# The last tile's low parts on VectorE instead of GpSimd, with one V copy and the other norm's output moved behind them

## The chip, the cores and the metric

One Trainium2 chip, all 8 cores. Each core takes one of the 8 sequences and runs the same program; nothing passes between cores. The metric is device time in microseconds of the slowest core. The engines are TensorE (PE in the profile, with its weight loads as PEld), VectorE (DVE), ScalarE (ACT), GpSimd (POOL) and the DMA queues of SyncE (SP). They run their own instruction streams and meet only at semaphores.

## The reference, cut to what matters

Per sequence of 512 rows by 128 columns, three residual blocks: a half-weighted feed-forward block, an attention layer, and the same feed-forward block again. The change lies in the attention layer, between its projections and its first scores:

```python
x = x + 0.5 * _L0_ffn_ref(_layernorm(x))
x = x + _L0_attn_ref(_layernorm(x))      # the change is in here
x = x + 0.5 * _L0_ffn_ref(_layernorm(x))

def _L0_attn_ref(x, ...):
    h = _rms_norm(x, norm1_w)
    q, k, v = h @ wq.T, h @ wk.T, h @ wv.T           # 16 heads of 8 columns
    q = _apply_rope(q, cos, sin, pair_swaps)
    k = _apply_rope(k, cos, sin, pair_swaps)
    scores = einsum('bhqd,bhkd->bhqk', q, k) / sqrt(D_K)   # causal
    ctx = softmax(scores) @ v
    y = x + ctx @ wo.T
    ...
```

## The kernel before

The 512 rows are four tiles of 128, in two halves of two. For each tile, TensorE projects q, k and v into one bank of PSUM (`pe_qkv`). VectorE turns q and k by the rotary tables: two products with the cos and the sin table (`dve_rope_products`, L779 and L783) and their sum into `qk` (`dve_rope_sum`, L791). ScalarE copies V out of the bank (`act_values`, L798) and then writes the rounded high parts of q and k into the wide layouts `qx` and `kx` (`act_qk_hi`, L805 and L807), in which each head has a slot of 32 columns. GpSimd computes the low parts, the rounded-off rest, into the same slots (`pool_qk_lo`, L812 for q and L813 for k, two subtractions of 128x128 elements each with both inputs in SBUF). TensorE then transposes the slots of each tile (`pe_columns`, L823), five transposes a tile: kT twice and qT for the first group of four heads, kT and qT for the second.

The engine streams are written out by hand. Around the change they stand like this.

- **VectorE.** Per half: products of both tiles, then sums of both tiles. After the second half come four subtract-and-scale instructions (`dve_layernorm`, L192, output `y`), which write the layernorm that the attention block adds to its result much later. Then it masks heads 2 and 3 of the first group out of the transposed keys into `wide` (`dve_k`, L841), and then takes row maxima of trial scores (L859).
- **ScalarE.** Per tile: V, q high, k high. Then heads 0 and 1 of `wide` (`act_k`, L835), then `qT` (`act_q`, L829), and further groups.
- **GpSimd.** Per tile the two subtractions, for all four tiles. After them it splits two weight matrices for the feed-forward part of the attention layer (`pool_weights_lo`, L688, output `iw`, two subtractions of 128x512 with both inputs in SBUF), whose result is needed at the second group of exponentials.
- **TensorE.** `pe_columns` waits per tile for the low parts (semaphore `qk_lo`, which GpSimd raises once a tile). Behind the last tile's transposes stand six matmuls on zeros (`pe_keep_clock`, L722), and then the trial scores for the maxima (`pe_max`, L850 and L852), which need `qT` from ScalarE and all four heads of `wide`, two from ScalarE and two from VectorE.

Elsewhere in the program a helper of the feed-forward block (`gated_lo`, L380) does a subtraction of 128x256 with two inputs in SBUF, for some chunks on VectorE and for others on GpSimd; a helper on GpSimd (L183, L1072) raises four small columns to a power.

Of the kernel before, what the change touches and what calls it, by code (L numbers as in the profile page):

```python
# [18 lines left out]
F32 = mybir.dt.float32  # L19
# [4 lines left out]
ALU = mybir.AluOpType  # L24
# [5 lines left out]
NT = S // P  # L30
HALVES = 2
# [3 lines left out]
NH, DK = 16, 8  # L35
# [17 lines left out]
Q_HI, Q_LO = slice(0, 2 * DK), slice(2 * DK, 3 * DK)  # L53
K_LO = slice(DK, 2 * DK)
# [493 lines left out]
def build(nc, x_in, ffn_w12, ffn_h, ffn_w3, ffn_scales, ffn_s3, attn_qkvo, attn_w13, attn_w2, attn_norms,  # L548
          tables, out):
    with ExitStack() as ctx:  # L550
        def sem(name):
            return ctx.enter_context(nc.semaphore(name))
# [4 lines left out]
        v, g = nc.vector, nc.gpsimd  # L557
# [94 lines left out]
        w3s_ready, v_zeroed = sem("w3s_ready"), sem("last_ctx_bank_zeroed")  # L652
        hn_ready, hT_hi = sem("hn_ready"), sem("hT_hi")
        rope_step, rope_done = sem("rope_step"), sem("rope_done")
        qk_hi, qk_lo = sem("qk_hi"), sem("qk_lo")
        max_hi, max_ready = sem("max_hi"), sem("max_ready")
        scores, exps, masks = sem("scores"), sem("exps"), sem("masks")
        ctx_done, ctx_read = sem("ctx_done"), sem("ctx_read")
# [128 lines left out]
        def dve_rope_sum(dve, i):  # L787
            slot = i % 2
            turned = qk[:, i].rearrange("p q d -> p (q d)")
            dve.wait_ge(rope_step, i + 1)  # L790
            v.tensor_tensor(turned, cos_part[:, slot], sin_part[:, slot], ALU.add).then_inc(rope_done, 1)  # L791

        def heads_of(i, n):
            return qk[:, i, n].rearrange("p (h d) -> p h d", d=DK)

        def act_values(act, i):
            act.wait_ge(rope_step, i + 1)
            act.activation(V[:, i, :, 0:DK], M.bank(("qkv", i))[:, 2 * D:3 * D].rearrange("p (h d) -> p h d", d=DK),  # L798
                           ACT.Copy, scale=ln[1].factor[:, i:i + 1]).then_inc(M.read["act"], 1)

        def act_qk_hi(act, i):

            twice = [P, NH, 2, DK]
            act.wait_ge(rope_done, i + 1)
            act.activation(q_cols[:, i, :, Q_HI].rearrange("p h (n d) -> p h n d", d=DK),  # L805
                           heads_of(i, 0).unsqueeze(2).to_broadcast(twice), ACT.Copy)
            act.activation(k_cols[:, i, :, 0:3 * DK].rearrange("p h (n d) -> p h n d", d=DK)[:, :, 0:3:2, :],  # L807
                           heads_of(i, 1).unsqueeze(2).to_broadcast(twice), ACT.Copy).then_inc(qk_hi, 1)

        def pool_qk_lo(pool, i):  # L810
            pool.wait_ge(qk_hi, i + 1)
            g.tensor_tensor(q_cols[:, i, :, Q_LO], heads_of(i, 0), q_cols[:, i, :, 0:DK].bitcast(F32), ALU.subtract)  # L812
            g.tensor_tensor(k_cols[:, i, :, K_LO], heads_of(i, 1), k_cols[:, i, :, 0:DK].bitcast(F32),  # L813
                            ALU.subtract).then_inc(qk_lo, 1)

        def pe_columns(pe, names):

            banks = [M.pe_take(pe, name) for name in names]
            for i in range(NT):
                pe.wait_ge(qk_lo, i + 1)  # L820
                for (name, c), bank in zip(names, banks):
                    t = kx if name.startswith("kT") else qx
                    done = pe.transpose(bank[:, i * P:(i + 1) * P], t[:, i, c * P:(c + 1) * P].bitcast(F32), ident[:, :])  # L823
                    if i == NT - 1:
                        done.then_inc(M.filled, 1)
# [5 lines left out]
        def act_k(act, c, heads):  # L831

            M.wait_filled(act, ("kT", c))
            for r in heads:
                last = act.activation(kz[:, HG * c + r], M.bank(("kT", c)), ACT.Copy, scale=rows[:, r:r + 1])  # L835
            last.then_inc(M.read["act"], 1)
# [179 lines left out]
        with nc.Block() as block:  # L1016
# [27 lines left out]
            @block.gpsimd  # L1044
            def _(pool):
                g.memset(exponent[:, :], -0.5)
                g.memset(zeros[:, :], 0.0).then_inc(zeros_ready, 1)
                pool.wait_ge(zeros_ready, 1)
                g.affine_select(out=ident[:, :], in_=zeros[:, :], compare_op=ALU.not_equal, fill=1.0, base=0,
                                pattern=[[-1, P]], channel_multiplier=1).then_inc(ident_ready, 1)  # L1050
                g.memset(q_cols[:, :, :, PADS].bitcast(F32), 0.0)
                g.memset(k_cols[:, :, :, M_COL:M_COL + 2].bitcast(F32), 1.0)
                g.memset(k_cols[:, :, :, M_COL + 2:].bitcast(F32), 0.0)
                g.memset(V[:, :, :, DK:DK + 1], 1.0)
                g.memset(V[:, :, :, DK + 1:], 0.0).then_inc(consts, 1)
                pool.wait_ge(consts, 1)
                for j in range(HALVES):
                    ln[0].pool_factor(pool, j)
                weights_hi(pool, "h1a", g.tensor_copy, pool_hi)
                f1.pool_gated(pool, 0, [0])  # L1060
                weights_hi(pool, "h1b", g.tensor_copy, pool_hi)
                f1.pool_gated(pool, 0, range(1, KC))
                f1.pool_gated(pool, 1)
                pool_constants(pool)
                for j in range(HALVES):
                    ln[1].pool_factor(pool, j)

                    cols = slice(NTH * j, NTH * (j + 1))
                    g.tensor_scalar(lnorm_base[:, cols], ln[1].mv[:, cols, 1], 1.0, EPS, ALU.mult,
                                    ALU.add).then_inc(lnorm_step, 1)  # L1070
                    pool.wait_ge(lnorm_step, j + 1)
                    g.tensor_tensor(lnorm[:, cols], lnorm_base[:, cols], exponent[:, :], ALU.pow).then_inc(lnorm_ready, 1)  # L1072
                for i in range(NT):
                    pool_qk_lo(pool, i)
                for name in POOL_LO:
                    pool_weights_lo(pool, name)
                for c in range(NG):
                    pool_mask(pool, c)
                for j in range(HALVES):
                    ln[2].pool_base(pool, j)  # L1080
                    ln[2].pool_factor(pool, j)
                for j in range(HALVES):
                    ln[3].pool_factor(pool, j)
                for j in range(HALVES):
                    f2.pool_gated(pool, j)

            @block.scalar
            def _(act):
# [16 lines left out]
                act_table(act, ACT.Exp)  # L1105
                act.wait_ge(consts, 1)
                act_hT(act, 1)
                for i in range(NT):
                    act_values(act, i)
                    act_qk_hi(act, i)  # L1110
                act_k(act, 0, [0, 1])
                act_q(act, "qT", 0)
                for c in (1, 2):
# [38 lines left out]
            def _(dve):  # L1152
# [45 lines left out]
                ln[1].dve_mean_variance(dve, 1, xh[1])  # L1198
                dve_hn(dve, 1)
                ln[1].dve_base(dve, 1)  # L1200
                for j in range(HALVES):
                    for i in ln[1].tiles(j):
                        dve_rope_products(dve, i)
                    for i in ln[1].tiles(j):
                        dve_rope_sum(dve, i)
                for j in range(HALVES):
                    dve_layernorm(dve, j)
                dve_k(dve, 0, [2, 3])
# [222 lines left out]
```

## Time and profile before

| what | value |
|---|---|
| median of 3 runs | 149.18 us (148.95 to 149.3) |
| the profiled execution's own time | 149.17 us |
| span of its slowest core (core 1) | 147.3 us |
| spans of the 8 cores | 145.5 to 147.3 us |
| busy: PE, PEld, DVE, ACT, POOL | 129.9, 97.4, 81.5, 88.4, 35.6 us |
| mean granted TensorE clock | 1.000, core 0 0.998, core 4 0.988 |

The span runs from the first to the last instruction of a core; the time of the run is 1.87 us longer. A row of the timeline gives the start, the busy time (of all instructions that the row joins), the engine, the line, the operation, output and inputs with their shapes, the count, and in brackets how long the engine stood idle before and what ended that. Successive instructions of an engine overlap by some hundredths of a microsecond at their ends, so the distance between two starts is shorter than one duration. The profile page and the times are those of one execution; times below are from the start of core 1's span unless a core is named.

### The profile page before, as it was taken

How to read it: one execution, taken by the hardware profiler on the slowest of the kernel's cores; microseconds unless marked ns; L12 is line 12 of the kernel's file. 1: busy time of each engine (PE TensorE's matmuls, PEld its weight loads, DVE VectorE, ACT ScalarE, POOL GpSimd, SP SyncE). 2: the span in 40 equal slices, each digit the busy share in tenths (PEclk: the TensorE clock that was granted, in tenths of full speed). 3: DMA queues.
4: the chain of work that ended last, by engine and by line, in shares of the span. 5: the costliest groups of instructions: out<-in, count | busy, mean ns of one | idle time of the engine just before them, and what ended most of it. 6: DMA issues, size and time to landing. Idle time of an engine off the chain costs nothing.

```text
span 147.3 us, 3260 instructions; the slowest of 8 cores (145.5 to 147.3 us)
## 1 busy us (share of the span) xinstructions
PE 129.9 (88%) x920; PEld 97.4 (66%) x920; DVE 81.5 (55%) x207; ACT 88.4 (60%) x196; POOL 35.6 (24%) x66
## 2 busy tenths in 40 slices
PE   4696799999888799999999999697699987999992
PEld 1264498899744465567557565445399755999992
DVE  1629567554488479989848911023564767453011
ACT  4034699652466599488728759673352258997520
POOL 6316640000445900013305114230300123300000
PEclk9999999999999999999999999999999999999999
DMA  4767204530100000000000000000000000000002
GB/s 104 173 220 206 85 7 99 117 105 12 64 0 2 0 4 2 0 0 0 2 4 0 0 4 0 0 4 0 2 0 4 0 0 7 0 4 4 4 0 71
DMA packets 2612, 4.84 MB, mean 33 GB/s; under 512 B 672, under 2 KB 1056, under 8 KB 2592
## 3 DMA queue, kind: packets, MB, share of 16 engines
q1 hardware_dynamic: 2448, 4.56, 11.4%
q8 instruction: 13, 0.21, 0.6%
q14 instruction: 7, 0.06, 0.1%
q10 hardware_dynamic: 144, 0.01, 0.1%
HBM read 4.30 MB, written 0.26 MB: 31 GB/s over the span
## 4 chain that ended last, share of the span: by engine, by line
PE 75%; issue 7%; DVE 7%; ACT 6%; DMA 2%; POOL 1%; DVEq 0%; ACTq 0%; POOLq 0%
PE psum L413 19%; PE psum L890 9%; PE psum L447 8%; PE psum L850 7%; PE psum L924 6%; PE psum L311 5%; PE psum L302 4%; PE psum L823 4%; PE psum L852 2%; ACT wide L835 2%; DMA x<-in_x 2%; PE psum L327 2%; PE psum L766 2%; PE psum L722 1%; PE psum L251 1%
## 5 line engine op out<-in xcount | busy, mean ns | idle before, releaser
L413 PE MATMUL psum<-wide,h 128*128 128x256 f32 x256 | 32.0, 285 | 0.8 <-issue 0.5
L413 PEld LDWEIGHTS psum<-wide,h 128*128 128x128 f32 x256 | 31.0, 192 | 1.6 <-issue 1.6
L859 DVE TENSOR_REDUCE neg_max<-psum 128x1 f32<-128x384 f32 (+3 forms) x44 | 25.7, 637 | 4.8 <-PE psum L852 4.3
L901 ACT ACTIVATE place<-psum 128x512 f32<-128x512 f32 x40 | 22.2, 616 | 9.8 <-PE psum L890 9.5
L850 PE MATMUL psum<-wide,qT 128*128 128x512 f32 (+1 forms) x44 | 18.0, 427 | 0.7 <-ACT qT L829 0.4
L912 POOL TENSOR_SCALAR_AFFINE_SELECT place<-place 128x512 f32<-128x512 f32 x16 | 10.0, 635 | 35.6 <-ACT place L901 35.6
L890 PE MATMUL psum<-qT,wide 128*128 128x384 f32 (+2 forms) x64 | 17.9, 356 | 0.5 <-ACT place L901 0.2
L722 PE MATMUL psum<-zero 128*128 128x512 bf16 x44 | 13.0, 421 | 2.0 <-DVE ones L1155 2.0
L183 POOL TENSOR_TENSOR ln_factor<-ln_base,exponent 128x2 f32<-128x2 f32 x8 | 5.6, 694 | 32.2 <-DVE ln_base L163 31.9
L437 ACT ACTIVATE hy<-psum,scales 128x256 f32<-128x256 f32 x16 | 7.6, 476 | 9.2 <-PE psum L413 8.9
L890 PEld LDWEIGHTS psum<-qT,wide 128*128 128x128 f32 x64 | 10.3, 192 | 3.4 <-issue 3.1
L852 PE MATMUL psum<-mask,ident 128*128 128x128 bf16 (+2 forms) x44 | 11.2, 254 | 0.0
L924 PE MATMUL psum<-place,V 128*16 128x256 f32 (+3 forms) x144 | 9.8, 404 | 1.1 <-ACT ctxs L941 1.1
L455 DVE TENSOR_TENSOR x<-x,psum 128x256 f32<-128x256 f32 x6 | 2.5, 421 | 14.3 <-PE psum L447 14.3
L311 PE MATMUL psum<-place,raw_w 128*128 128x256 f32 x32 | 8.0, 388 | 2.5 <-DVE hf L357 2.2
L850 PEld LDWEIGHTS psum<-wide,qT 128*128 128x128 f32 x44 | 8.3, 189 | 2.7 <-issue 2.5
L430 DVE TENSOR_TENSOR wide<-g,wide 128x256 fp32r<-128x256 f32 x16 | 6.7, 424 | 5.9 <-ACT g L424 5.9
L835 ACT ACTIVATE wide<-psum,tables 128x512 fp32r<-128x512 f32 x14 | 8.6, 714 | 1.7 <-PE psum L823 1.7
L335 ACT ACTIVATE g<-psum,scales 128x256 f32<-128x256 f32 x16 | 7.3, 466 | 3.6 <-PE psum L311 2.1
L380 POOL TENSOR_TENSOR wide<-hf,wide 128x256 fp32r<-128x256 f32 x10 | 7.1, 729 | 9.2 <-ACT wide L341 9.2
L357 DVE SCALAR_TENSOR_TENSOR hf<-psum,scales,g 128x256 f32<-128x256 f32 x16 | 7.5, 480 | 2.9 <-ACT g L335 2.2
L852 PEld LDWEIGHTS psum<-mask,ident 128*128 128x128 bf16 x44 | 4.2, 96 | 7.0 <-issue 5.4
(112 smaller groups left out, 206.8 us busy)
## 6 DMA issues: line engine op xcount, KB each, us to landing
raw_h<-in_ffn_h SPq DMA_DIRECT2D x4, 512.0 KB, 5.6
raw_w<-in_ffn_w SPq DMA_DIRECT2D x2, 256.0 KB, 4.0
place<-in_attn_w SPq DMA_DIRECT2D x2, 256.0 KB, 4.0
x<-in_x SPq DMA_DIRECT2D x1, 256.0 KB, 3.0
w<-in_ffn_w SPq DMA_DIRECT2D x1, 256.0 KB, 2.7
wa<-in_attn_qkvo SPq DMA_DIRECT2D x1, 256.0 KB, 3.6
iw<-in_attn_w SPq DMA_DIRECT2D x1, 256.0 KB, 2.6
out_x<-x SPq DMA_DIRECT2D x2, 128.0 KB, 1.7
```

The costliest lines, as they stand in the source:

```text
L311: pe.matmul(bank, w[:, c * P:(c + 1) * P], self.b.xTw[:, j], start=True, stop=True).then_inc(self.ring.filled, 1)
L413: last = pe.matmul(bank, w[:, k, cols], self.b.H[:, j, src, k, dp], start=(k == 0 and dp == HI), stop=(k == KC - 1 and dp == LO))
L447: last = pe.matmul(bank[:, i * P:(i + 1) * P], self.b.hy[:, j, k, i * P:(i + 1) * P], w[:, k, :], start=(k == 0 and i == 0), stop=(k == KC ...
L722: pe.matmul(psum[:, bank, :], zeros.to_broadcast([P, P]), zeros.to_broadcast([P, S]), start=True, stop=True)
L835: last = act.activation(kz[:, HG * c + r], M.bank(("kT", c)), ACT.Copy, scale=rows[:, r:r + 1])
L850: pe.matmul(heads, qT[:, c, i * P:(i + 1) * P], kz[:, HG * c + r0:HG * c + r0 + n, 0:width], start=True, stop=False)
L852: pe.matmul(heads[:, :, i * P:width], ident16[:, :], mask16[:, :].unsqueeze(1).to_broadcast([P, n, P]), start=False, stop=True).then_inc(X ...
L859: v.tensor_reduce(neg_max[:, c % 2, i, r0:r0 + n], seen, AX_X, ALU.max, negate=True).then_inc(X.read["dve"], 1)
L890: last = pe.matmul(bank[:, col:col + S - j * P if j != 3 else S], kz[:, HG * c + r, j * P:(j + 1) * P], qT[:, c, j * P:S], start=True, sto ...
L901: act.activation(PT[:, c % 2, u], psum[:, score_bank(n), :], ACT.Exp, scale=SCALE).then_inc(exps, 1)
L912: g.affine_select(out=view, in_=view, compare_op=ALU.is_ge, fill=0.0, base=0, pattern=[[0, HG], [1, P]], channel_multiplier=-1).then_inc(m ...
L924: last = pe.matmul(psum[SLOT * r:SLOT * r + NV, bank, first:past], V[:, j, HG * c + r, :], PT[:, c % 2, u, at + first:at + past], start=(j ...
```

## The change

The low parts of the last tile (tile 3) go from GpSimd to VectorE. Three orders change with it: VectorE sums tile 2 before it takes the products of tile 3; ScalarE copies V of tile 3 after the high parts of tile 3; and VectorE's four instructions of `dve_layernorm` stand behind the new subtractions. TensorE waits for the last tile on a semaphore of its own.

```diff
-        qk_hi, qk_lo = sem("qk_hi"), sem("qk_lo")
+        qk_hi, qk_lo, last_qk_lo = sem("qk_hi"), sem("qk_lo"), sem("last_qk_lo")
...
-        def pool_qk_lo(pool, i):
-            pool.wait_ge(qk_hi, i + 1)
-            g.tensor_tensor(q_cols[:, i, :, Q_LO], heads_of(i, 0), q_cols[:, i, :, 0:DK].bitcast(F32), ALU.subtract)
-            g.tensor_tensor(k_cols[:, i, :, K_LO], heads_of(i, 1), k_cols[:, i, :, 0:DK].bitcast(F32),
-                            ALU.subtract).then_inc(qk_lo, 1)
+        def qk_lo_parts(engine, unit_engine, i, done):
+            engine.wait_ge(qk_hi, i + 1)
+            unit_engine.tensor_tensor(q_cols[:, i, :, Q_LO], heads_of(i, 0), q_cols[:, i, :, 0:DK].bitcast(F32),
+                                      ALU.subtract)
+            unit_engine.tensor_tensor(k_cols[:, i, :, K_LO], heads_of(i, 1), k_cols[:, i, :, 0:DK].bitcast(F32),
+                                      ALU.subtract).then_inc(done, 1)
...
-                pe.wait_ge(qk_lo, i + 1)
+                if i < NT - 1:
+                    pe.wait_ge(qk_lo, i + 1)
+                else:
+                    pe.wait_ge(last_qk_lo, 1)
...
-                for i in range(NT):
-                    pool_qk_lo(pool, i)
+                for i in range(NT - 1):
+                    qk_lo_parts(pool, g, i, qk_lo)
                 for name in POOL_LO:
                     pool_weights_lo(pool, name)
...
-                for i in range(NT):
+                for i in range(NT - 1):
                     act_values(act, i)
                     act_qk_hi(act, i)
+                act_qk_hi(act, NT - 1)
+                act_values(act, NT - 1)
...
-                for j in range(HALVES):
-                    for i in ln[1].tiles(j):
-                        dve_rope_products(dve, i)
-                    for i in ln[1].tiles(j):
-                        dve_rope_sum(dve, i)
+                for i in ln[1].tiles(0):
+                    dve_rope_products(dve, i)
+                for i in ln[1].tiles(0):
+                    dve_rope_sum(dve, i)
+                for i in ln[1].tiles(1):
+                    dve_rope_products(dve, i)
+                    dve_rope_sum(dve, i)
+                dve.wait_ge(consts, 1)
+                qk_lo_parts(dve, v, NT - 1, last_qk_lo)
                 for j in range(HALVES):
                     dve_layernorm(dve, j)
```

On VectorE, in the second half of the rotary stage, the difference of the two programs reads as follows (lines with a minus stand only before, lines with a plus only after; `cos_part` and `sin_part` are the products, `qx` and `kx` the layouts whose low parts are written, `y` is the norm's output).

```order
 L779 SCALAR_TENSOR_TENSOR cos_part<-psum,ln_factor,tables 128x256 [waits misc_filled,ln1_factor_ready,rope_done]
 L783 SCALAR_TENSOR_TENSOR sin_part<-psum,ln_factor,tables 128x128x2
+L791 TENSOR_TENSOR qk<-cos_part,sin_part 128x256 [waits rope_step]
 L779 SCALAR_TENSOR_TENSOR cos_part<-psum,ln_factor,tables 128x256 [waits misc_filled,ln1_factor_ready,rope_done]
 L783 SCALAR_TENSOR_TENSOR sin_part<-psum,ln_factor,tables 128x128x2
-L791 TENSOR_TENSOR qk<-cos_part,sin_part 128x256 [waits rope_step] x2
+L791 TENSOR_TENSOR qk<-cos_part,sin_part 128x256 [waits rope_step]
+L812 TENSOR_TENSOR qx<-qk,qx 128x16x8 [waits pool_consts,qk_hi]
+L814 TENSOR_TENSOR kx<-qk,kx 128x16x8
 L192 TENSOR_SCALAR y<-x,ln_mv,lnorm_factor 128x128 [waits lnorm_ready,ln1_factor_ready]
```

The sum of tile 2 has moved ahead of the products of tile 3, and two subtractions, of which the first waits for ScalarE, have come between the last sum and the norm's output.

On ScalarE, tiles 2 and 3 before:

```order
L798 ACTIVATE V<-psum,ln_factor 128x16x8 [waits rope_step]
L805 ACTIVATE qx<-qk 128x16x16 [waits rope_done]
L807 ACTIVATE kx<-qk 128x32x8
L798 ACTIVATE V<-psum,ln_factor 128x16x8 [waits rope_step]
L805 ACTIVATE qx<-qk 128x16x16 [waits rope_done]
L807 ACTIVATE kx<-qk 128x32x8
L835 ACTIVATE wide<-psum,tables 128x512 [waits misc_filled]
```

and the same place in the changed program, whose L839 is the L835 of before:

```order
L798 ACTIVATE V<-psum,ln_factor 128x16x8 [waits rope_step]
L805 ACTIVATE qx<-qk 128x16x16 [waits rope_done]
L807 ACTIVATE kx<-qk 128x32x8
L805 ACTIVATE qx<-qk 128x16x16 [waits rope_done]
L807 ACTIVATE kx<-qk 128x32x8
L798 ACTIVATE V<-psum,ln_factor 128x16x8 [waits rope_step]
L839 ACTIVATE wide<-psum,tables 128x512 [waits misc_filled]
```

The second V copy has moved behind the second pair of high parts.

On GpSimd, from the second of its tiles in this stage on (the k subtraction has the line number 814 after the change):

```order
+L814 TENSOR_TENSOR kx<-qk,kx 128x16x8
 L812 TENSOR_TENSOR qx<-qk,qx 128x16x8 [waits qk_hi]
-L813 TENSOR_TENSOR kx<-qk,kx 128x16x8
-L812 TENSOR_TENSOR qx<-qk,qx 128x16x8 [waits qk_hi]
-L813 TENSOR_TENSOR kx<-qk,kx 128x16x8
+L814 TENSOR_TENSOR kx<-qk,kx 128x16x8
 L688 TENSOR_TENSOR iw<-place,iw 128x512 [waits w_dve_hi] x2
```

One pair of subtractions is gone, and the two weight subtractions (`iw`) stand directly behind tile 2's pair.

## Rows read from the trace of the kernel before

**Rows 1.** The page's chain that ended last, shares by engine.

```profile
PE 75%; issue 7%; DVE 7%; ACT 6%; DMA 2%; POOL 1%; DVEq 0%; ACTq 0%; POOLq 0%
```

**Rows 2.** Timeline of TensorE: first transposes of tiles 2 and 3, first trial scores.

```profile
48.53 0.41 PE L823 MATMUL psum<-ident,kx 128*128 128x128 f32 x2 [1.38 <-POOL kx L813]
...
49.40 0.41 PE L823 MATMUL psum<-ident,kx 128*128 128x128 f32 x2
...
51.80 0.47 PE L850 MATMUL psum<-wide,qT 128*128 128x512 f32 x1 [0.35 <-ACT qT L829]
```

**Rows 3.** Timeline of ScalarE between the sums and the transposed queries.

```profile
46.65 0.42 ACT L805 ACTIVATE qx<-qk 128x256 fp32r<-128x256 f32 x1 [0.74 <-DVE qk L791]
46.98 0.40 ACT L807 ACTIVATE kx<-qk 128x256 fp32r<-128x256 f32 x1
...
47.53 0.40 ACT L805 ACTIVATE qx<-qk 128x256 fp32r<-128x256 f32 x1
47.84 0.40 ACT L807 ACTIVATE kx<-qk 128x256 fp32r<-128x256 f32 x1
49.79 1.27 ACT L835 ACTIVATE wide<-psum,tables 128x512 fp32r<-128x512 f32 x2 [1.55 <-PE psum L823]
50.95 0.60 ACT L829 ACTIVATE qT<-psum 128x512 fp32r<-128x512 f32 x1
```

**Rows 4.** Timeline of GpSimd: low parts of tile 2, then the weights.

```profile
47.52 0.46 POOL L812 TENSOR_TENSOR qx<-qk,qx 128x128 fp32r<-128x128 f32 x1 [1.54 <-ACT kx L807]
47.94 0.45 POOL L813 TENSOR_TENSOR kx<-qk,kx 128x128 fp32r<-128x128 f32 x1
...
49.21 2.48 POOL L688 TENSOR_TENSOR iw<-place,iw 128x512 fp32r<-128x512 f32 x2
```

**Rows 5.** Timeline of VectorE: the second half's rotary stage to `dve_k`.

```profile
44.57 0.48 DVE L779 SCALAR_TENSOR_TENSOR cos_part<-psum,ln_factor,tables 128x256 f32<-128x256 f32 x1 [0.95 <-PE psum L766]
44.97 0.47 DVE L783 SCALAR_TENSOR_TENSOR sin_part<-psum,ln_factor,tables 128x256 f32<-128x256 f32 x1
...
46.15 0.75 DVE L791 TENSOR_TENSOR qk<-cos_part,sin_part 128x256 f32<-128x256 f32 x2
46.82 1.25 DVE L192 TENSOR_SCALAR y<-x,ln_mv,lnorm_factor 128x128 f32<-128x128 f32 x4
49.92 1.41 DVE L841 TENSOR_SCALAR wide<-psum,tables 128x512 fp32r<-128x512 f32 x2 [1.85 <-PE psum L823]
```

**Rows 6.** Timeline of VectorE: two dependent small instructions, a semaphore of its own between.

```profile
59.07 0.18 DVE L865 CAST qx<-neg_max 128x16 fp32r<-128x16 f32 x1
59.36 0.19 DVE L867 TENSOR_TENSOR qx<-neg_max,qx 128x16 fp32r<-128x16 f32 x1
```

**Rows 7.** L380 on VectorE: all six instructions, then two in the timeline.

```profile
L380 DVE TENSOR_TENSOR wide<-hf,wide x6: 419/426/767, 15.4 to 128.1; 128x256 fp32r<-128x256 f32 x6
...
15.36 0.77 DVE L380 TENSOR_TENSOR wide<-hf,wide 128x256 fp32r<-128x256 f32 x1 [0.61 <-ACT wide L341]
...
20.97 0.76 DVE L380 TENSOR_TENSOR wide<-hf,wide 128x256 fp32r<-128x256 f32 x1 [0.45 <-ACT wide L341]
```

**Rows 8.** L380 on GpSimd at the same two places.

```profile
14.44 1.41 POOL L380 TENSOR_TENSOR wide<-hf,wide 128x256 fp32r<-128x256 f32 x2
...
20.70 0.74 POOL L380 TENSOR_TENSOR wide<-hf,wide 128x256 fp32r<-128x256 f32 x1 [2.12 <-ACT wide L341]
```

**Rows 9.** The last of the four L192 on VectorE, shown alone.

```profile
47.59 0.48 DVE L192 TENSOR_SCALAR y<-x,ln_mv,lnorm_factor 128x128 f32<-128x128 f32 x1
```

**Rows 10.** A power on GpSimd and two sums on VectorE at once.

```profile
42.57 0.69 POOL L1072 TENSOR_TENSOR lnorm_factor<-lnorm_base,exponent 128x2 f32<-128x2 f32 x1
...
42.87 0.75 DVE L791 TENSOR_TENSOR qk<-cos_part,sin_part 128x256 f32<-128x256 f32 x2
```

**Rows 11.** Core 4, two stretches: length, busy (count) of PE, PEld, DVE, ACT, POOL, granted clock, DMA.

```profile
5.00:8.00 3.00, 1.49 (x8) 0.50 (x6) 2.18 (x13) 0.09 (x1) 1.41 (x2) 1.00 0.73 169
8.00:11.00 3.00, 2.81 (x10) 2.07 (x9) 1.16 (x3) 0.76 (x2) 0.87 (x1) 0.61 0.75 254
```

## The prediction

> **What bounds the kernel now.** I read the chain that ended last first: three quarters of it are TensorE [rows 1]. A saving on another engine therefore counts only at a place where TensorE stands and waits for it. The chain in order of time then shows such a place between 46 and 52 us, where it runs sum (DVE), k high (ACT), q low and k low (POOL), transposes, `wide`, `qT`, trial scores. The timelines of the engines give the numbers. TensorE waits 1.38 us for GpSimd's low parts of tile 2 and starts at 48.53; tile 3's transposes start at 49.40, and the first trial score at 51.80, released by ScalarE's `qT` [rows 2]. Behind that score VectorE is busy nearly without a gap and nothing is tied to a fixed moment (no DMA lands there that anyone waits for), so a shift of the first score goes through to the end at full size. The question is when the first trial score starts.
>
> **The new order, as if no engine disturbed another.** VectorE: the sine product of tile 2 starts at 44.97 and takes 0.47, so it ends at 45.44 [rows 5]. The sum now follows at once and waits for that product through a semaphore of VectorE's own; between such a pair the trace has 59.36 - (59.07 + 0.18) = 0.11 us [rows 6]. The sum runs from 45.55 to 45.97 (two take 0.75, one 0.42) instead of 46.15 to 46.57 [rows 5]. ScalarE starts q high 0.08 after a sum, k high 0.33 later and takes 0.40 for it [rows 3], so tile 2's high parts are done at 46.78. GpSimd's q low follows 0.14 behind (before: 47.38 to 47.52), its k low 0.42 later [rows 4]: 46.92, and 47.34 to 47.79. That is 0.6 us earlier. With tile 3's pair gone, the first weight subtraction starts at about 47.75, not at 49.21.
> Tile 3 on VectorE: cos 45.88, sine 46.28 to 46.75, and now the sum really stands on the 0.11: 46.86 to 47.28, which is 0.38 **later** than before (its end was 46.90, [rows 5]). ScalarE no longer copies V in between, so q high is at 47.36 and k high ends at 48.08 instead of 48.24 [rows 3]. VectorE would start q low at 48.18. A subtraction of 128x128 is half of L791's 128x256; from its 0.42 and the 0.33 between two starts I take 0.29 and 0.20. Both are done at 48.67, and TensorE starts tile 3 at 48.80 instead of 49.40, 0.6 earlier. V's copy, 0.36 long, falls into ScalarE's idle 1.55 us before `wide` [rows 3] and costs nothing. The norm's output does cost something: four instructions, 1.25 us [rows 5], from 48.6 to 49.8, where before they lay in VectorE's idle 1.85 us. `dve_k` could start at 49.3 by its data and starts at 49.8, ends at 51.2, and becomes the last input of the first score: 51.3 instead of 51.80. So undisturbed the gain would be 0.5 us. That is a rival below, because of the next part.
>
> **Two inputs in SBUF against GpSimd.** VectorE's L380 is of the same kind as the new subtractions. Undisturbed it takes 0.42 us; twice it took 0.77 and 0.76 [rows 7]. Both times GpSimd was inside a subtraction with two inputs in SBUF, which ended at 14.44 + 1.41 = 15.85 and 20.70 + 0.74 = 21.44 [rows 8], and VectorE ended at 16.13 and 21.73, so 0.28 and 0.29 after GpSimd. That is the time for streaming 256 columns and nothing else: VectorE had stood until GpSimd was through. The last of the four L192 tells the same. It took 0.48, though they start only (47.59 - 46.82) / 3 = 0.26 apart: GpSimd's q low started at 47.52, this L192 at 47.59, and it ended at 48.07, 0.09 behind GpSimd's 47.98 [rows 4, 5, 9].
> The Trainium skill has this as a rule (SBUF — State Buffer, "Who interferes with whom"): VectorE and GpSimd share a pair of ports, which a VectorE instruction with two SBUF inputs, or one in a 2-port mode, needs against a GpSimd instruction that reads SBUF; the later one blocks until the first is through. L380 and L192 agree with it. Two sums beside a 0.69 us power on GpSimd did not: they took their usual 0.75 [rows 10], so I trust "for the whole instruction" only for GpSimd's wide subtractions. By the rule the subtractions here wait, against the 48.67 of the paragraph above.
>
> Now the same step with it. GpSimd's two weight subtractions take 1.26 and 1.22, back to back, 2.48 in all [rows 4]. The first begins at 47.75. It may be later by up to 0.3, because tile 3's sum (46.86) and tile 2's q low (46.92) now meet too: whichever is second waits for the other, at most the sum's 0.28 of streaming or GpSimd's 0.46. I take 0.12 of it, so 47.87 to 49.13. VectorE's q low is ready at 48.2 to 48.5, in the middle of it, and so ends at about 49.13 + 0.15 = 49.28 (0.15 is half of 0.28, for half the columns). From there it depends on who gets in next.
> - GpSimd's second weight subtraction gets in before k low: it runs to about 50.5, k low ends at 50.65, TensorE starts tile 3 at 50.78, 1.38 later than before. `qT` and the first score go with it: 51.80 + 1.38 = 53.18. VectorE: four L192 at 0.26 from 50.57 on, `dve_k` at 51.61 instead of 49.92, its end at 53.02, and 0.14 on to the score, 53.16. Both ways agree.
> - It gets in behind k low, before or among the L192: tile 3 starts at 49.6, but the L192 wait until 50.65, three more stand behind, `dve_k` starts at 51.4 and ends at 52.85: first score at 53.0, 1.2 later.
> The row for who gets in is thin: before, GpSimd's q low came in between the third and the fourth L192 with nothing added to its own 0.46 [rows 4, 9], so a waiting GpSimd isn't held off by a run of VectorE instructions. I take 1.3 to 1.4 us. Nothing hides it: the subtractions stand in front of TensorE, and the L192 in front of `dve_k`. Sum against the profiled execution: 149.17 + 1.35 = 150.5, its own time being 0.01 under the median of 149.18.
>
> **The rivals.**
> 1. *No blocking of these instructions, the kernel gets faster.* It would take that the short, strided subtractions slip between GpSimd's reads as the sums did beside the power [rows 10]. Then the first score is at 51.3 and the time 149.17 - 0.5 = 148.65. Against it are the three blocked instructions [rows 7, 9]. It decides if q low takes 0.3 us, not 1.1. Chance 0.17.
> 2. *VectorE keeps the ports once it has them.* It waits for the first weight subtraction only, and GpSimd's second one waits for both subtractions and all four L192. Tile 3 starts at 49.61, `dve_k` at 50.45, the first score at 52.0: 0.2 later, 149.35. Instructions of VectorE follow each other closely, which speaks for it; q low of before, let in among the L192, against. With GpSimd in between after two or three L192 it is again the forecast. Chance 0.13.
> 3. *The clock falls too.* In the forecast TensorE stands some 1.8 us ahead of tile 3, where before its longest wait here was 1.38. Core 4 was busy 1.49 of 3 us from 5 to 8 us, and was granted 0.61 in the next 3 us, which is 2.4 GHz for a part of them and 1.2 GHz for the rest [rows 11]: 0.39 of 3 us, about 1.2 us of full-speed time lost. I take 1 us of it. That on top gives 151.5. For it speaks the longer gap, against it the matmuls on zeros and the 1.38 us that left the clock alone. Chance 0.07.
>
> **How the numbers follow.** Forecast (GpSimd's second subtraction gets in somewhere): 0.63, 150.5, own range 150.1 to 150.8 (from 1.2 less 0.2 for a collision that costs nothing, and 1.38 plus 0.2 for one that costs the most). With rival 2 at its lower end that is 0.76, and a part of rival 3 makes 0.8: 149.2 to 151.1. A measurement of this kernel tells about 0.2%, 0.3 us, from nothing. Faster: rival 1, 0.18. Same: most of rival 2, 0.12. Slower: forecast, rival 3 and the rest of rival 2, 0.70.
>
> **What the profile after would show.** (a) Tile 2's transposes start 0.3 to 0.6 earlier relative to the sine product. (b) GpSimd's first `iw` subtraction starts 0.1 to 0.4 after its k low, before VectorE's q low. (c) q low takes about 1 us and ends 0.15 behind the first `iw` subtraction. (d) Either k low or an L192 takes about 1.3 us and ends just behind the second. (e) `dve_k` starts 1.5 us later, with no idle time before it. (f) The first trial score starts 1.2 to 1.4 later, the rest is a copy of before. The prediction is wrong if (c) shows 0.3 us (rival 1), or if GpSimd's second `iw` subtraction is the one that is long (rival 2), or if the delay of the first score is taken up before the end, for which I see no slack.

## The result, and the profile after

| | before | after |
|---|---|---|
| median | 149.24 us (148.95 to 149.55, 6 runs) | 152.62 us (151.13 to 153.41, 6 runs) |
| ratio | | 1.0205, interval 1.0181 to 1.023 |
| spans of the 8 cores in the profiled execution | 145.5 to 147.3 | 147.7 to 151.6 |
| mean granted clock, lowest core | 0.988 | 0.977 |

The change made the kernel slower by 3.1 us (0.0205 times 149.24); the medians lie 3.4 apart, since the ratio takes only executions in the usual, fast state and so leaves out the one of 153.41 us, which is the profiled one, though an execution of 152.06 us (the change once more, below) shows the same fall of the clock. The forecast was 150.5 with a range up to 151.1, so the direction was right and the size was not: more than twice the 1.35 us of the forecast.

The executions after the change scatter by 2.3 us, those before by 0.6. The spans point at the clock: cores 0, 1 and 6 of the profiled execution keep a clock of 1.000 and end at 147.7, 149.1 and 148.0, while core 4, the slowest, has 0.977 and ends at 151.6. Core 1, the core of the rows of before, comes first; its clock is whole. In what follows D is the start of the first trial score less the start of tile 2's sine product (L783) on the same core. Before, it is 51.80 - 44.97 = 6.83 us [rows 2, 5], and 6.82 to 6.84 on all eight cores. Below, "q low" and "k low" are the subtractions that write the low parts of q (L812) and of k (L814). The columns of the rows are those of the timeline before. VectorE of core 1 after the change, which answers to [rows 5]:

```profile
44.87 0.48 DVE L783 SCALAR_TENSOR_TENSOR sin_part<-psum,ln_factor,tables 128x256 f32<-128x256 f32 x1
45.45 0.70 DVE L791 TENSOR_TENSOR qk<-cos_part,sin_part 128x256 f32<-128x256 f32 x1
...
47.04 0.43 DVE L791 TENSOR_TENSOR qk<-cos_part,sin_part 128x256 f32<-128x256 f32 x1
48.38 1.18 DVE L812 TENSOR_TENSOR qx<-qk,qx 128x128 fp32r<-128x128 f32 x1 [0.92 <-ACT kx L807]
49.49 1.35 DVE L814 TENSOR_TENSOR kx<-qk,kx 128x128 fp32r<-128x128 f32 x1
50.76 1.10 DVE L192 TENSOR_SCALAR y<-x,ln_mv,lnorm_factor 128x128 f32<-128x128 f32 x4
51.78 1.39 DVE L845 TENSOR_SCALAR wide<-psum,tables 128x512 fp32r<-128x512 f32 x2
```

GpSimd of the same core, which answers to [rows 4], the last two rows each shown alone:

```profile
45.42 0.46 POOL L814 TENSOR_TENSOR kx<-qk,kx 128x128 fp32r<-128x128 f32 x1
47.11 0.67 POOL L812 TENSOR_TENSOR qx<-qk,qx 128x128 fp32r<-128x128 f32 x1 [1.24 <-ACT kx L807]
...
48.15 1.26 POOL L688 TENSOR_TENSOR iw<-place,iw 128x512 fp32r<-128x512 f32 x1
...
49.38 1.30 POOL L688 TENSOR_TENSOR iw<-place,iw 128x512 fp32r<-128x512 f32 x1
```

Put the two side by side. Each of the new subtractions (L812, L814) ends right behind a weight subtraction of GpSimd: 49.56 against 49.41, and 50.84 against 50.68, so 0.15 and 0.16 later. Undisturbed, such a subtraction takes 0.29 us (an experiment below shows it); here the two took 1.18 and 1.35. And there are two meetings more: tile 2's sum (45.45) falls into GpSimd's k low of tile 1, which ends at 45.88, and takes 0.70; and GpSimd's q low of tile 2 (47.11) meets tile 3's sum (47.04) and takes 0.67 instead of 0.46.

TensorE of core 1, which answers to [rows 2]:

```profile
48.33 0.41 PE L827 MATMUL psum<-ident,kx 128*128 128x128 f32 x2 [1.29 <-POOL kx L814]
...
50.98 0.41 PE L827 MATMUL psum<-ident,kx 128*128 128x128 f32 x2 [1.91 <-DVE kx L814]
...
51.55 1.47 PE L722 MATMUL psum<-zero 128*128 128x512 bf16 x6
53.38 0.47 PE L854 MATMUL psum<-wide,qT 128*128 128x512 f32 x1 [0.35 <-DVE wide L845]
```

D is 53.38 - 44.87 = 8.51 us, 1.68 more than before, and 8.51 or 8.52 on the four cores (0, 1, 3, 6) whose clock is whole in this stretch. On the other four TensorE runs slower behind its 1.91 us of standing. Core 4, by stretches (length, busy and count of PE, PEld, DVE, ACT, POOL, then the granted clock, the DMA share and GB/s):

```profile
47.00:50.00 3.00, 1.53 (x13) 1.08 (x11) 1.98 (x4) 1.69 (x5) 2.15 (x3) 1.00 0.00 0
50.00:53.00 3.00, 1.27 (x6) 1.21 (x7) 3.00 (x7) 0.73 (x2) 1.43 (x2) 0.66 0.00 0
53.00:56.00 3.00, 3.00 (x10) 1.13 (x7) 0.92 (x2) 3.00 (x6) 0.00 (x0) 0.50 0.00 0
56.00:59.00 3.00, 3.00 (x17) 1.99 (x16) 2.38 (x4) 1.43 (x4) 0.00 (x0) 0.70 0.01 3
59.00:62.00 3.00, 3.00 (x20) 1.95 (x18) 3.00 (x7) 2.87 (x6) 0.00 (x0) 1.00 0.03 5
```

and its TensorE:

```profile
51.73 0.66 PE L827 MATMUL psum<-ident,kx 128*128 128x128 f32 x2 [1.91 <-DVE kx L814]
...
52.82 2.77 PE L722 MATMUL psum<-zero 128*128 128x512 bf16 x6
55.02 0.99 PE L854 MATMUL psum<-wide,qT 128*128 128x512 f32 x1
```

The six matmuls on zeros take 2.77 us instead of 1.47, and the first trial score 0.99 instead of 0.47: the 1.2 GHz level (0.50 of the full clock from 53 to 56 us). The first score waits for those zeros, no longer for `wide`, and D is 55.02 - 45.61 = 9.41, another 0.90. From there to the end core 4 needs 151.6 - 55.02 = 96.6 us, and core 1 149.1 - 53.38 = 95.7 (before 95.5, a small difference of which more below), another 0.9. So core 4 lost about 1.8 us to the clock on top of the 1.68. It also reached the sine product 0.74 us later than core 1 (45.61 against 44.87); that is not unusual, as before the change the cores differ by up to 1.9 us in it. Of the six executions after the change, five have at least one core with a mean clock of 0.977 (in that of 152.54 us the lowest is 0.987), and the time is that of the slowest core.

**The theories.** Theory 1: the 1.68 us are VectorE and GpSimd blocking each other, and nothing else of the change costs anything. Theory 2: the rest, about 1.4 of the 3.1 us, is TensorE's clock, which falls on some of the cores because TensorE stands too long ahead of tile 3. Rivals: the new orders on VectorE and ScalarE cost the time themselves; and the low clock came by chance, or from something else that the change brought.

### The profile page after: what moved, and what is told of

Read it like the earlier page. It is cut to its first block, busy times and chain, and to the rows that moved or that the text cites. A ratio compares the mean times of both kernels' runs of the same rounds, so it can differ in the third digit from the quotient of the medians.

```text
span 151.6 us, 3258 instructions; the slowest of 8 cores (147.7 to 151.6 us)
## 1 busy us (share of the span) xinstructions
PE 132.7 (88%) x917; PEld 98.6 (65%) x920; DVE 84.5 (56%) x209; ACT 88.6 (58%) x196; POOL 35.0 (23%) x64
## 4 chain that ended last, share of the span: by engine, by line
PE 72%; issue 7%; DMA 7%; DVE 6%; ACT 5%; DVEq 0%; ACTq 0%; SPq 0%
PE psum L413 18%; PE psum L894 9%; PE psum L447 7%; PE psum L854 7%; PE psum L928 6%; DMA raw_h<-in_ffn_h 4%; PE psum L302 4%; PE psum L827 3%; PE psum L311 3%; PE psum L722 3%; PE psum L856 3%; DMA x<-in_x 2%; PE psum L327 2%; ACT wide L839 2%; PE psum L766 2%
## 5 line engine op out<-in xcount | busy, mean ns | idle before, releaser
L854 PE MATMUL psum<-wide,qT 128*128 128x512 f32 (+1 forms) x44 | 19.2, 455 | 0.1
L722 PE MATMUL psum<-zero 128*128 128x512 bf16 x41 | 14.1, 477 | 2.1 <-DVE ones L1161 2.0
L856 PE MATMUL psum<-mask,ident 128*128 128x128 bf16 (+2 forms) x44 | 11.8, 267 | 0.0
L839 ACT ACTIVATE wide<-psum,tables 128x512 fp32r<-128x512 f32 x14 | 8.5, 694 | 4.7 <-PE psum L827 4.6
L854 PEld LDWEIGHTS psum<-wide,qT 128*128 128x128 f32 x44 | 8.8, 200 | 1.9 <-issue 1.6
L722 PEld LDWEIGHTS psum<-zero 128*128 128x128 bf16 x44 | 5.0, 115 | 7.2 <-issue 5.7
L380 POOL TENSOR_TENSOR wide<-hf,wide 128x256 fp32r<-128x256 f32 x10 | 7.1, 729 | 9.2 <-ACT wide L341 9.2
```

Of the source, the lines that this page charges most:

```text
L722: pe.matmul(psum[:, bank, :], zeros.to_broadcast([P, P]), zeros.to_broadcast([P, S]), start=True, stop=True)
L854: pe.matmul(heads, qT[:, c, i * P:(i + 1) * P], kz[:, HG * c + r0:HG * c + r0 + n, 0:width], start=True, stop=False)
L856: pe.matmul(heads[:, :, i * P:width], ident16[:, :], mask16[:, :].unsqueeze(1).to_broadcast([P, n, P]), start=False, stop=True).then_inc(X ...
```

## The experiments

**Weight subtractions out of the way.** GpSimd's two weight subtractions go to its idle time ahead of the second norm's powers; all else is the changed kernel.

```diff
                 pool_constants(pool)
+                for name in POOL_LO:
+                    pool_weights_lo(pool, name)
                 for j in range(HALVES):
                     ln[1].pool_factor(pool, j)
...
                 for i in range(NT - 1):
                     qk_lo_parts(pool, g, i, qk_lo)
-                for name in POOL_LO:
-                    pool_weights_lo(pool, name)
```

> The changed kernel, but GpSimd's two weight subtractions stand ahead of the second norm's powers, in its idle time from 22 to 37 us. Theory 1: no subtraction meets them any more, q low and k low take 0.3 us each, dve_k starts right behind the four L192, D is 6.5 us (0.3 less than before the change), time 148.9 us, ratio 0.998. Theory 2: TensorE's gaps are no longer than before, the clock stays at 1.00 in this stretch on all cores. Rival (the new orders cost the time): D stays above 8 us and the time above 150.5 us.

Measured: 149.11 us against 149.52 of before on the same chip, ratio 0.9979 (0.9955 to 1.0004). D is 6.55 or 6.56 on all eight cores, and the clock 1.00 from 44 to 62 us on all of them. VectorE of core 1:

```profile
45.65 0.70 DVE L791 TENSOR_TENSOR qk<-cos_part,sin_part 128x256 f32<-128x256 f32 x1
...
48.59 0.29 DVE L812 TENSOR_TENSOR qx<-qk,qx 128x128 fp32r<-128x128 f32 x1 [0.92 <-ACT kx L807]
48.79 0.28 DVE L814 TENSOR_TENSOR kx<-qk,kx 128x128 fp32r<-128x128 f32 x1
48.99 1.11 DVE L192 TENSOR_SCALAR y<-x,ln_mv,lnorm_factor 128x128 f32<-128x128 f32 x4
50.02 1.40 DVE L845 TENSOR_SCALAR wide<-psum,tables 128x512 fp32r<-128x512 f32 x2
```

1.18 and 1.35 have become 0.29 and 0.28. Only the early sum still meets GpSimd (0.70). The whole loss is gone, 8.51 to 6.56, with every new order of the change on VectorE and ScalarE in place: the rival that blames the orders is out. What stays is the gain that the change could have had, 0.27 us of D; the time agrees with that, but its interval takes in no change.

**The control.** The same move in the kernel before the change.

```diff
                 pool_constants(pool)
+                for name in POOL_LO:
+                    pool_weights_lo(pool, name)
                 for j in range(HALVES):
                     ln[1].pool_factor(pool, j)
...
-                for name in POOL_LO:
-                    pool_weights_lo(pool, name)
```

> The kernel before the change, with only the two weight subtractions of GpSimd moved to its idle time ahead of the second norm's powers, as a control for the run in which the changed kernel has them there. All theories: nothing waits for them in either place and nothing of VectorE meets them in the old one but dve_k, which reads PSUM; D stays 6.83 us and the time 149.2 us, within 0.2%. If it gets faster, part of the gain of the other run is not the change's.

Measured: 149.34 us against 149.52, ratio 0.999 (0.9975 to 1.0004), D 6.82 to 6.84. The move by itself does nothing that can be told; where the weight subtractions stand matters only to the changed kernel.

**Weight subtractions behind the low parts.** GpSimd waits for the last tile's low parts before it takes the weights.

```diff
+                pool.wait_ge(last_qk_lo, 1)
                 for name in POOL_LO:
                     pool_weights_lo(pool, name)
```

> The changed kernel, but GpSimd waits for the last tile's low parts before its two weight subtractions. I measure D, the first trial score less the start of tile 2's sine product: 6.83 us before, 8.51 us after the change on the cores at full clock. Theory 1 (GpSimd and VectorE block each other): q low and k low take 0.3 us each and not 1.2 and 1.3, tile 3's transposes start about 2 us earlier, but now the four L192 meet the weight subtractions, and dve_k starts at about the same late moment: D 8.0 to 8.6. Theory 2 (TensorE's clock falls when it stands too long): the gap ahead of tile 3 is gone, but a gap of 1.5 to 2 us ahead of the first score takes its place; the clock may fall on some cores still. Time 150.5 to 152.6 us. Rival (the new orders on VectorE and ScalarE cost the time, whatever GpSimd does): q low and k low keep their length.

Measured: 152.38 us against 149.52, ratio 1.0178 (1.0148 to 1.0208). D is 8.49 to 8.51 on all cores: the same loss at another instruction. On core 1 q low and k low take 0.29 and 0.28, and the norm's output (L192), which TensorE does not want at all, pays. VectorE, the instructions of L192 shown alone (the third and fourth stand joined in the third row):

```profile
46.96 0.34 DVE L192 TENSOR_SCALAR y<-x,ln_mv,lnorm_factor 128x128 f32<-128x128 f32 x1
47.22 1.38 DVE L192 TENSOR_SCALAR y<-x,ln_mv,lnorm_factor 128x128 f32<-128x128 f32 x1
...
48.52 1.55 DVE L192 TENSOR_SCALAR y<-x,ln_mv,lnorm_factor 128x128 f32<-128x128 f32 x2
```

GpSimd beside it:

```profile
47.25 1.26 POOL L688 TENSOR_TENSOR iw<-place,iw 128x512 fp32r<-128x512 f32 x1 [0.90 <-DVE kx L814]
...
48.47 1.26 POOL L688 TENSOR_TENSOR iw<-place,iw 128x512 fp32r<-128x512 f32 x1
```

The second L192 waits for the first weight subtraction, though its record starts 0.03 us ahead of it: it ends at 48.60, right behind the other's 48.51. The third waits for the second weight subtraction. One instruction of VectorE is let in between two of GpSimd, no more. It is the same turn-taking as q low and k low in the changed kernel. TensorE then stands 2.30 us ahead of the first score instead of 1.91 ahead of tile 3:

```profile
51.53 0.47 PE L854 MATMUL psum<-wide,qT 128*128 128x512 f32 x1 [2.30 <-DVE wide L845]
```

Core 0 of the profiled execution loses its clock behind that (0.70 and 0.73 from 53 to 59 us, span 150.9), as theory 2 allowed, but only core 0: the other seven stood as long and kept 1.00 there.

**The gap filled.** Seven more matmuls on zeros between tile 2's transposes and the wait for tile 3.

```diff
-KEEP_CLOCK = {"start": 10, "xT f": 2, "hT 0": 2, "qkv 1": 3, "hT 1": 2, "qkv 3": 5, "max": 6,
+KEEP_CLOCK = {"start": 10, "xT f": 2, "hT 0": 2, "qkv 1": 3, "hT 1": 2, "qkv 3": 5, "last tile": 7, "max": 6,
...
                 else:
+                    if len(names) > 1:
+                        pe_keep_clock(pe, "last tile")
                     pe.wait_ge(last_qk_lo, 1)
```

> The changed kernel with seven more matmuls on zeros on TensorE between the transposes of tile 2 and the wait for tile 3. Theory 2: the granted clock stays at 1.00 from 47 to 56 us on all cores; the blocking stays, so D is 8.51 us on all cores, and the time is 149.24 + 1.68 = 150.9 us. Rival (the low clock of four cores after the change has nothing to do with TensorE's gap): some cores still show 0.5 to 0.8 in that stretch and the time stays at 152 to 153 us.

Measured: 151.1 us against 149.52, ratio 1.0111 (1.0086 to 1.0136), which is 1.66 us. D is 8.51 or 8.52 on all eight cores, and the clock is 1.00 from 44 to 62 us on all of them. TensorE of core 1:

```profile
48.69 1.69 PE L722 MATMUL psum<-zero 128*128 128x512 bf16 x7
50.77 0.41 PE L829 MATMUL psum<-ident,kx 128*128 128x128 f32 x2 [0.38 <-DVE kx L814]
...
51.34 1.47 PE L722 MATMUL psum<-zero 128*128 128x512 bf16 x6
53.17 0.47 PE L856 MATMUL psum<-wide,qT 128*128 128x512 f32 x1 [0.36 <-DVE wide L847]
```

The wait is 0.38 us instead of 1.91, and the six zeros take 1.47 or 1.48 everywhere. The blocking alone is worth 1.7 us, and filling the gap takes back the rest: from 1.0205, or 1.0193 in the repeat below, to 1.0111.

**The gap without VectorE.** The kernel before, with GpSimd's weight subtractions put between its low parts of tile 2 and of tile 3. VectorE has nothing that they could block there.

```diff
-                for i in range(NT):
+                for i in range(NT - 1):
                     pool_qk_lo(pool, i)
                 for name in POOL_LO:
                     pool_weights_lo(pool, name)
+                pool_qk_lo(pool, NT - 1)
```

> The kernel before the change, with GpSimd's two weight subtractions (2.48 us) put between its low parts of tile 2 and of tile 3, so that TensorE stands longer ahead of tile 3 with nothing moved on VectorE or ScalarE. Tile 3 and D come 2.5 us later: D 9.3 us. TensorE stands about 2.6 us ahead of tile 3, after the change it was 1.91. Theory 2 (the clock falls after such a gap): several cores are granted 0.5 to 0.8 right behind it, and the time is above 149.3 + 2.5 = 151.8 us, up to 153.5. Rival (the clock falls for another reason that came with the change, such as VectorE's or the ports' load): all cores stay at 1.00 there and the time is 151.8 us.

Measured: 153.16 us against 149.14, ratio 1.0274 (1.0224 to 1.0325), 4.1 us. Every core is granted 0.50 to 0.65 from 50 to 53 us, and D is 9.64 to 10.14 instead of the 9.3 that the 2.48 us would make. TensorE of core 6:

```profile
51.81 0.66 PE L823 MATMUL psum<-ident,kx 128*128 128x128 f32 x2 [2.54 <-POOL kx L813]
...
52.91 2.77 PE L722 MATMUL psum<-zero 128*128 128x512 bf16 x6
55.11 0.99 PE L850 MATMUL psum<-wide,qT 128*128 128x512 f32 x1
```

The clock falls with nothing of the change on VectorE or ScalarE, and on eight cores of eight with a wait of 2.54 us, against four of eight with 1.91. The rival that blames something else of the change is out. The mean clocks of all executions say the same. In the kernel before, as it ran beside these experiments, 22 of 336 cores have a mean below 0.99 (it can also come from a fall at 8 to 14 us, as on core 3 after the change). In the repeat of the change below it is 33 of 48, with the gap filled 5 of 40, here 32 of 32. So that it is the standing of TensorE, and not chance, is shown from both sides: filled, it is as rare as before within what 40 cores can tell; made longer, it happens everywhere. How the length of one wait and the chance of a fall go together is not shown, as the 2.30 us above cost one core of eight.

**The sums in their old order.** The changed kernel with both products first and then both sums, so that tile 2's sum no longer meets tile 1's k low.

```diff
                 for i in ln[1].tiles(1):
                     dve_rope_products(dve, i)
+                for i in ln[1].tiles(1):
                     dve_rope_sum(dve, i)
```

> The changed kernel, but VectorE takes both products of tiles 2 and 3 and then both sums, as before. It tests whether the early sum, which met GpSimd's k low of tile 1 and took 0.70 us, is a part of the loss. Theory 1: GpSimd's weight subtractions start at about the same time behind tile 2 and still stand between the low parts and the L192; k low may end earlier by 1 us, but dve_k starts as late as before: D 8.3 to 8.6, time 150.8 to 152.6. Rival (the order of the sums costs a good part): D under 8.0.

Measured: 150.79 us against 149.14, ratio 1.0103 (1.007 to 1.0136), D 8.27 to 8.29. VectorE and GpSimd of core 1:

```profile
46.33 0.75 DVE L791 TENSOR_TENSOR qk<-cos_part,sin_part 128x256 f32<-128x256 f32 x2
48.28 0.44 DVE L812 TENSOR_TENSOR qx<-qk,qx 128x128 fp32r<-128x128 f32 x1 [1.20 <-ACT kx L807]
48.64 1.35 DVE L814 TENSOR_TENSOR kx<-qk,kx 128x128 fp32r<-128x128 f32 x1
49.91 2.06 DVE L192 TENSOR_SCALAR y<-x,ln_mv,lnorm_factor 128x128 f32<-128x128 f32 x4
```

```profile
48.12 0.46 POOL L814 TENSOR_TENSOR kx<-qk,kx 128x128 fp32r<-128x128 f32 x1
48.53 2.59 POOL L688 TENSOR_TENSOR iw<-place,iw 128x512 fp32r<-128x512 f32 x2
```

Both sums are back at 0.75 together. The early sum was worth nothing: without it D is 0.23 us **smaller**. The time is 1.3 us under that of the change repeated on this chip (152.1, below), though D only moved by 0.23 at whole clock; the rest fits the clock, which costs these cores less. TensorE now stands 0.69 us ahead of tile 3 instead of 1.91. Still 3 of 8 cores of the profiled execution are granted 0.50 to 0.59 from 50 to 53 us, but their D is that of the others, since the slower zeros end in time. D and the time were expected at 8.3 to 8.6 and 150.8 to 152.6 us; both came out just under the lower ends.

**The change once more**, on the chip of the last two runs, with no edit.

> The changed kernel once more, on the chip of the other runs. D is 8.51 us at full clock on the cores whose clock holds, and up to 9.4 on others. Theory 1 and 2 together: the time is 1.7 us above before where the clock holds on all cores, and 3 us and more in the usual execution, as some of eight cores nearly always lose clock: ratio 1.015 to 1.025.

Measured: 152.1 us against 149.14, ratio 1.0193 (1.015 to 1.0235). D is 8.52 on two cores and 8.70 to 9.42 on six. TensorE of core 1, whose clock fell (0.50 from 50 to 56 us):

```profile
50.59 0.66 PE L827 MATMUL psum<-ident,kx 128*128 128x128 f32 x2 [1.91 <-DVE kx L814]
...
51.68 2.76 PE L722 MATMUL psum<-zero 128*128 128x512 bf16 x6
53.88 0.99 PE L854 MATMUL psum<-wide,qT 128*128 128x512 f32 x1
```

D is 9.40 there and 96.5 us follow to the end, as on core 4 above. Its fastest execution, 151.08, is 1.9 us above before; the 1.7 us of a clock that holds everywhere were not seen in six.

**Two tiles on VectorE.** What the runs point to: weights early, sums in the old order, low parts of tiles 2 **and** 3 on VectorE, V of tile 3 and the norm's output behind, as in the change. The edit is against the changed kernel.

```diff
                 pool_constants(pool)
+                for name in POOL_LO:
+                    pool_weights_lo(pool, name)
...
-                for i in range(NT - 1):
+                for i in range(NTH):
                     qk_lo_parts(pool, g, i, qk_lo)
-                for name in POOL_LO:
-                    pool_weights_lo(pool, name)
...
                 for i in ln[1].tiles(1):
                     dve_rope_products(dve, i)
+                for i in ln[1].tiles(1):
                     dve_rope_sum(dve, i)
                 dve.wait_ge(consts, 1)
-                qk_lo_parts(dve, v, NT - 1, last_qk_lo)
+                for i in ln[1].tiles(1):
+                    qk_lo_parts(dve, v, i, last_qk_lo)
...
-                if i < NT - 1:
+                if i < NTH:
                     pe.wait_ge(qk_lo, i + 1)
                 else:
-                    pe.wait_ge(last_qk_lo, 1)
+                    pe.wait_ge(last_qk_lo, i - NTH + 1)
```

> A version meant to be faster than both: weight subtractions of GpSimd early, VectorE's sums in the order of before, low parts of tiles 2 and 3 both on VectorE, V of tile 3 and the norm's output behind, as in the change. No GpSimd subtraction is left in this stretch but those of tiles 0 and 1. Tile 2's low parts start 2.51 us after the sine product, tile 3's end at 3.63, tile 3's transposes start at 3.76 and the first score 2.40 later: D 6.16 us, 0.67 less than before, 0.4 less than with one tile on VectorE. Time 148.85 us against 149.5, ratio 0.9955. If D is as forecast and the time isn't, the first score is no longer what bounds the end.

Measured: 148.45 us against 149.14, ratio 0.9952 (0.9929 to 0.9974), faster than both. D is 6.16 or 6.17 on all eight cores and the mean clock 1.000 on all. VectorE of core 1:

```profile
43.31 0.48 DVE L783 SCALAR_TENSOR_TENSOR sin_part<-psum,ln_factor,tables 128x256 f32<-128x256 f32 x1
...
45.83 0.29 DVE L812 TENSOR_TENSOR qx<-qk,qx 128x128 fp32r<-128x128 f32 x1 [0.58 <-ACT kx L807]
46.03 0.29 DVE L814 TENSOR_TENSOR kx<-qk,kx 128x128 fp32r<-128x128 f32 x1
46.44 0.29 DVE L812 TENSOR_TENSOR qx<-qk,qx 128x128 fp32r<-128x128 f32 x1
46.65 0.28 DVE L814 TENSOR_TENSOR kx<-qk,kx 128x128 fp32r<-128x128 f32 x1
```

TensorE of core 1:

```profile
46.47 0.41 PE L827 MATMUL psum<-ident,kx 128*128 128x128 f32 x2 [0.97 <-DVE kx L814]
...
49.48 0.47 PE L854 MATMUL psum<-wide,qT 128*128 128x512 f32 x1 [0.36 <-DVE wide L845]
```

Four subtractions of VectorE meet none of GpSimd. D was expected at 6.16 and the ratio at 0.9955: once no instructions of the two engines meet, the sum from the rows is good to a hundredth. That the time agrees as well is partly luck. From the first score to the end the cores now take 95.7 to 95.9 us instead of 95.4 to 95.6, so of the 0.67 us only some 0.34 reach the end of the span. VectorE's first small instruction behind the maxima shows a part of that:

```profile
56.87 0.18 DVE L869 CAST qx<-neg_max 128x16 fp32r<-128x16 f32 x1
```

It starts 7.39 us after the first score, before it was 7.27 [rows 2, 6]; the rest is lost some 50 us later, and why isn't shown. Over all executions on this chip the mean span of a core fell by 0.4 us (146.37 to 145.99), and the time beyond the longest span fell by 0.3 as well (1.87 to 1.56), for which these runs show no reason.

## Why the prediction was wrong

- **What bounds, and where it counts: right for the delay, half right for a gain.** The first trial score is what matters. With the clock held, 1.68 us more of D made 1.66. But 0.67 us less of D took only some 0.34 off the spans, and the 0.7 us of the time (148.45 against 149.14) have another 0.3 in them that lies outside the spans.
- **The undisturbed sum: right within 0.05, but for one meeting.** q low and k low take 0.29 and start 0.20 apart, as taken. Forecast D was 51.3 - 44.97 = 6.33; measured with the weights out of the way it was 6.56, and 0.28 of that is tile 2's sum, which meets GpSimd. So the gain of rival 1, 0.5 us, would have been 0.27. Two terms partly cancel in the rest: the four L192 take 1.11 us, not 1.25, as the 1.25 of before had a meeting with GpSimd in it.
- **The blocking: right as a mechanism, for the forecast and against rivals 1 and 2.** q low ended 0.15 behind the first weight subtraction, k low 0.16 behind the second, and GpSimd got in before k low, the first of the two branches. The Trainium skill's rule (SBUF — State Buffer, "Who interferes with whom") names the later of the two engines as the one that blocks until the first is through. The trace agrees: q low started 0.23 us after the first weight subtraction and waited for it to end. VectorE and GpSimd therefore do not meet only at semaphores, as the description of the engines above has it.
- **The size of the blocking: 1.68, not 1.35 to 1.38.** The mis-sized term is the start of the first weight subtraction. Taken: 47.87, which is 2.90 after tile 2's sine product. Measured on core 1: 48.15 - 44.87 = 3.28, 0.38 later. Of that, 0.28 is the early sum: the working let it run "from 45.55 to 45.97" and did not see that GpSimd's k low of tile 1 is still running there; it took 0.70, not 0.42. The rest is the meeting of tile 3's sum with tile 2's q low, costed at 0.12 and measured at 0.67 - 0.46 = 0.21. Some 0.1 came back, since the working let GpSimd's second subtraction wait for q low (2.63 us from the start of the first to the end of the second) and it hardly did (50.68 - 48.15 = 2.53). For the same reasons tile 2's transposes came 0.10 us earlier after the sine product (3.46 against 3.56), not 0.3 to 0.6.
- **The step that failed: rival 3, the clock, at a chance of 0.07 and so left out of the sum.** TensorE's standing was forecast at 1.8 us and measured at 1.91, and the price of the fall was sought in the right place, a stretch of low clock. But the 1.38 us that left the clock alone before was taken as if it answered for 1.8. It doesn't: with 1.91, four of eight cores fell in the profiled execution and six of eight in the repeat; with 2.54, all (though with 2.30 at another place only one). And the time is that of the slowest core, so one core of eight is enough. The kernel comes near the forecast's 1.35 us only when the gap is filled (1.66). None of the three signs that the prediction gave for being wrong came up; the clock was not among them. The price was right for a middling core (taken 1 us; core 7 lost 0.3 of D and 0.7 behind it) and too low for the slowest (1.8).
- **The range** ended at 151.1 because rival 3 was cut off there. With the clock as a part of the forecast it would have had to reach past 153.

## What to carry to other kernels

Before a subtraction with two inputs in SBUF moves from GpSimd to VectorE, read what GpSimd does next: with its own work gone it starts the next item earlier, and here 2.5 us of work that nobody waited for came to stand in front of 0.5 us that TensorE waited for. Work on VectorE that nobody waits for (the norm's output) should not stand between two things that TensorE wants while GpSimd is busy, for here it was blocked just the same. And a delay ahead of TensorE can cost twice when TensorE stands through it: here 1.7 us, and another 1.4 by the clock. Count the cores, not the mean, and fill the gap with matmuls if it can't be closed.

## What the runs showed of the hardware that was not expected

- VectorE and GpSimd took turns when both had a next instruction waiting: with two weight subtractions back to back, exactly one instruction of VectorE got in between, be it a subtraction (q low, 48.38 to 49.56) or an L192 (47.22 to 48.60). GpSimd's wait for it was hardly visible: its second subtraction took 1.30 instead of 1.26, or 1.26 as ever.
- GpSimd paid as well when it was second: its 128x128 subtraction took 0.67 us instead of 0.46 behind a sum of VectorE that had started 0.07 us earlier.
- Whether a core's clock falls after a given wait is not fixed by the wait. With 1.91 us some cores of one execution fell and some didn't, with 2.30 us ahead of the first score one of eight did, and with the sums in the old order three of eight fell behind waits of 1.38 and 0.69 us, while before the change, with one wait of 1.38 us, none did in this stretch. What else decides it these runs don't show.
